# First expert layer of a two-layer network: biases carried in the fifth matrix pass, and the inner tile split before it is turned

### Which function is being tuned?

```python
def _L0_ffn_ref(x, scale, gate_w, gate_b, w1, b1, w2, b2):
    E, K, I = (16, 4, 192)
    ALPHA, LIMIT, EPS = (1.702, 7.0, 1e-05)

    def _swiglu(h):
        x_glu, x_lin = jnp.split(h, 2, axis=-1)
        x_glu = jnp.minimum(x_glu, LIMIT)
        x_lin = jnp.clip(x_lin, -LIMIT, LIMIT)
        return x_glu * jax.nn.sigmoid(ALPHA * x_glu) * (x_lin + 1.0)
    ...
    g = t @ gate_w.T + gate_b
    vals, idx = jax.lax.top_k(g, K)
    ...
    h = jnp.einsum('th,ehf->tef', t, w1) + b1
    h = _swiglu(h)
    y = jnp.einsum('tei,eih->teh', h, w2) + b2
    out = jnp.einsum('teh,te->th', y, full_w) * K
    return x + out.astype(x.dtype).reshape(Bx, Sx, Hx)
...
    h = _L0_tok_ref(x, ...)
    h = h + _L0_attn_ref(_layernorm(h, axis=-1), ...)
    h = h + _L0_ffn_ref(_layernorm(h, axis=-1), ...)
    h = h + _L1_attn_ref(_layernorm(h, axis=-1), ...)
    h = h + _L1_ffn_ref(_layernorm(h, axis=-1), ...)
    return h
```

### What does the change do?

The first experts' loop is rewritten. The gathered tile gets two further planes of 64 columns, zero but for ones in two columns; the tail of the features is turned twice, once as low beside high, and once as high beside the ones. The fifth pass, which multiplied the tail by the low part of the tail weights, now has the ones meet two rows that hold the expert's bias in high and low parts; the product of the low tail and the low weights falls away with this, and so do the two bias passes of 64 rows and the pick tile that VectorE made for them. The gate is one Silu of ScalarE on 1.702 times the clipped half instead of a Sigmoid and a product, and its factor 1/1.702 is applied where the inner tile is split. The split into high and low is done before the turn, on rows (ScalarE and VectorE), so that TensorE turns four planes in fp32r instead of two in float32, and ScalarE copies all four out at once. The copy of the result out of PSUM moves from ScalarE to VectorE. ScalarE's order and the step in which each stage is done change. The biases are loaded and split as 32 single-row pieces behind the weights, in the routing part.

```diff
             for c in range(0, n, self.CH):
                 m = min(self.CH, n - c)
-                self.pieces.append((src[:, c:c + m], hi[:, c:c + m], lo[:, c:c + m], p, m))
+                self.pieces.append((src[:, c:c + m], hi[:, c:c + m], lo[:, c:c + m], slice(0, p), m))
+        self.whole = len(self.pieces)
+        for src, hi, lo, p0 in rows:
+            self.pieces.append((src, hi, lo, slice(p0, p0 + 1), src.shape[1]))
         self.stage = ctx.enter_context(nc.sbuf_tensor(f"{prefix}_stage", [P, self.SLOTS, self.CH], F32))
...
             j = k % self.SLOTS
             act.wait_ge(self.loaded[j], 16 * (k // self.SLOTS + 1))
-            self.nc.scalar.copy(hi, self.stage[0:p, j, 0:m]).then_inc(self.high, 1)
+            if k == self.whole:
+                act.wait_ge(self.low, self.whole)
+            self.nc.scalar.copy(hi, self.stage[p, j, 0:m]).then_inc(self.high, 1)
 
     def subtract(self, eng):
         for k, (src, hi, lo, p, m) in enumerate(self.pieces):
             eng.wait_ge(self.high, k + 1)
-            eng.tensor_tensor(lo, self.stage[0:p, k % self.SLOTS, 0:m], hi.bitcast(F32),
+            eng.tensor_tensor(lo, self.stage[p, k % self.SLOTS, 0:m], hi.bitcast(F32),
                               ALU.subtract).then_inc(self.low, 1)
 
...
-        nc.scalar.copy(rows[:, :, 2 * P:2 * P + D2], of[:, :, P:D]).then_inc(sig.sem, 1)
+        nc.scalar.copy(rows[:, :, 2 * P + D2:2 * D], of[:, :, P:D]).then_inc(sig.sem, 1)
 
 
 def row_lows(nc, src, parts, sig):
     for g, rows in parts:
         of = src[:, g:g + rows.shape[1], :]
-        for a, b, n in ((P, 0, P), (2 * P + D2, P, D2)):
-            nc.gpsimd.tensor_tensor(rows[:, :, a:a + n], of[:, :, b:b + n], rows[:, :, a - n:a].bitcast(F32), ALU.subtract
+        for a, high, b, n in ((P, 0, 0, P), (2 * P, 2 * P + D2, P, D2)):
+            nc.gpsimd.tensor_tensor(rows[:, :, a:a + n], of[:, :, b:b + n], rows[:, :, high:high + n].bitcast(F32), ALU.subtract
                                     ).then_inc(sig.sem, 1)
 
...
-        routing(nc, stack, io, pre, E, K_B, blocks, row_ids, table, own_row, [
+        routing(nc, stack, io, pre, E, K_B, blocks, row_ids, table, None, [
             (io["b_w1"].rearrange("p a n -> p (a n)"), W1[:, 0].rearrange("p a e n -> p (a e n)"),
              W1[:, 1].rearrange("p a e n -> p (a e n)")),
             (io["b_w2"].rearrange("p a n -> p (a n)"), W2[:, 0].rearrange("p a e n -> p (a e n)"),
-             W2[:, 1].rearrange("p a e n -> p (a e n)"))], True)
+             W2[:, 1].rearrange("p a e n -> p (a e n)"))], True,
+            [(io["b_bias"][e:e + 1, cols], W[ONE:ONE + 1, 1, 1, e, :], W[ONE + 32:ONE + 33, 1, 1, e, :], ONE)
+             for W, cols in ((W1, slice(0, 2 * HE)), (W2, slice(2 * HE, 2 * HE + D))) for e in range(E)])
...
-        pick = [sb(f"pick{j}", [64, P], F32R) for j in range(W_)]
-        X = [sb(f"X{j}", [P, 3, P], F32R) for j in range(W_)]
+        X = [sb(f"X{j}", [P, 8, D2], F32R) for j in range(W_)]
         own = [sb(f"own{j}", [P, 1], I32) for j in range(W_)]
-        xk = [sb(f"xk{j}", [P, 3, P], F32R) for j in range(3)]
-        hk = [sb(f"hk{j}", [P, 3, P], F32R) for j in range(3)]
-        glu, lin, sg = ([sb(f"{n}{j}", [P, HE]) for j in range(3)] for n in ("glu", "lin", "sg"))
-        h = [sb(f"h{j}", [P, 2 * P]) for j in range(3)]
+        xk = [sb(f"xk{j}", [P, 4, P], F32R) for j in range(3)]
+        hk = [sb(f"hk{j}", [P, 4, P], F32R) for j in range(3)]
+        hs = [sb(f"hs{j}", [P, 8, D2], F32R) for j in range(3)]
+        glu, lin, sg = ([sb(f"{n}{j}", [P, HE]) for j in range(2)] for n in ("glu", "lin", "sg"))
...
-                    nc.gpsimd.indirect_dma_start(X[j][:, :, :].rearrange("p a n -> p (a n)").bitcast(F32), None, io["rows_b"],
+                    nc.gpsimd.indirect_dma_start(X[j][:, 0:6, :].rearrange("p a n -> p (a n)").bitcast(F32), None, io["rows_b"],
                                                  bass.IndirectOffsetOnAxis(own[j][:, :], 0), bounds_check=ROWS - 1,
                                                  oob_is_err=False).then_inc(gathered[j].sem, 16)
...
         def _(act):
-            act.wait_ge(consts, 16)
-            act.wait_ge(setup, W_ + 5)
-            nc.scalar.copy(BR[0:E, :], stage[:, :]).then_inc(split, 1)
+            act.wait_ge(setup, W_ + 3)
 
             def step(it, u, there):
+                m = u + 2
+                if there(m):
+                    act.wait_ge(x_t.sem, x_t.now(it, m))
+                    if not among_first(it, m, 3):
+                        act.wait_ge(up.sem, up.now(it, m - 3))
+                    nc.scalar.copy(xk[m % 3][:, :, :], ps[:, XB + m % 2, :].rearrange("p (a n) -> p a n", a=4)
+                                   ).then_inc(x_c.sem, 1)
+                if there(u):
+                    act.wait_ge(cut_g.sem, cut_g.now(it, u))
+                    if not among_first(it, u, 2):
+                        act.wait_ge(hidden.sem, hidden.now(it, u - 2))
+                    nc.scalar.activation(sg[u % 2][:, :], glu[u % 2][:, :], ACT.Silu, scale=SLOPE).then_inc(gate.sem, 1)
                 m = u - 2
                 if there(m):
                     act.wait_ge(h_t.sem, h_t.now(it, m))
                     if not among_first(it, m, 3):
                         act.wait_ge(down.sem, down.now(it, m - 3))
-
-                    nc.scalar.copy(hk[m % 3][:, 0:3:2, :], ps[:, HB + m % 2, 0:2 * P].rearrange("p (a n) -> p a n", a=2)
-                                   ).then_inc(h_h.sem, 1)
+                    nc.scalar.copy(hk[m % 3][:, :, :], ps[:, HB + m % 2, :].rearrange("p (a n) -> p a n", a=4)
+                                   ).then_inc(h_c.sem, 1)
                 if there(u):
-                    act.wait_ge(cut_g.sem, cut_g.now(it, u))
+                    act.wait_ge(hidden.sem, hidden.now(it, u))
                     if not among_first(it, u, 3):
-                        act.wait_ge(hidden.sem, hidden.now(it, u - 3))
-                    nc.scalar.activation(sg[u % 3][:, :], glu[u % 3][:, :], ACT.Sigmoid, scale=1.702).then_inc(gate.sem, 1)
-                m = u + 2
+                        act.wait_ge(h_t.sem, h_t.now(it, u - 3))
+                    nc.scalar.activation(hs[u % 3][:, 5:7, :], thirds(lin[u % 2])[:, 0:2, :], ACT.Copy, scale=1.0 / SLOPE
+                                         ).then_inc(h_h.sem, 1)
+
+            passes(act, blocks, step, -2, 2)
+
+        @block.vector
+        def _(dve):
+            for t in (*X, *hs):
+                nc.vector.memset(t[:, :, :].bitcast(F32), 0.0).then_inc(cleared, 1)
+            dve.wait_ge(cleared, W_ + 3)
+            for t, ones in (*((t, 6) for t in X), *((t, 4) for t in hs)):
+                nc.vector.memset(t[:, ones, 0:D2:32].bitcast(F32), 1.0).then_inc(setup, 1)
+
+            def step(it, u, there):
+                if there(u):
+                    dve.wait_ge(up.sem, up.now(it, u))
+                    if not among_first(it, u, 2):
+                        dve.wait_ge(gate.sem, gate.now(it, u - 2))
+                    nc.vector.tensor_scalar(glu[u % 2][:, :], ps[:, UP + u % 2, 0:HE], 7.0, None, ALU.min).then_inc(cut_g.sem, 1)
+                    if not among_first(it, u, 2):
+                        dve.wait_ge(h_l.sem, h_l.now(it, u - 2))
+                    nc.vector.tensor_scalar(lin[u % 2][:, :], ps[:, UP + u % 2, HE:2 * HE], 7.0, 1.0, ALU.min, ALU.add
+                                            ).then_inc(cut_l.sem, 1)
+                m = u - 1
                 if there(m):
-                    act.wait_ge(x_t.sem, x_t.now(it, m))
-                    if not among_first(it, m, 3):
-                        act.wait_ge(up.sem, up.now(it, m - 3))
-                    nc.scalar.copy(xk[m % 3][:, :, :], ps[:, XB + m % 2, 0:3 * P].rearrange("p (a n) -> p a n", a=3)
-                                   ).then_inc(x_c.sem, 1)
-                m = u - 4
+                    dve.wait_ge(h_h.sem, h_h.now(it, m))
+                    nc.vector.scalar_tensor_tensor(hs[m % 3][:, 0:2, :], thirds(lin[m % 2])[:, 0:2, :], 1.0 / SLOPE,
+                                                   hs[m % 3][:, 5:7, :].bitcast(F32), ALU.mult, ALU.subtract).then_inc(h_l.sem, 1)
+                    dve.wait_ge(h_2.sem, h_2.now(it, m))
+                    nc.vector.scalar_tensor_tensor(hs[m % 3][:, 2, :], lin[m % 2][:, P:D], 1.0 / SLOPE,
+                                                   hs[m % 3][:, 3, :].bitcast(F32), ALU.mult, ALU.subtract).then_inc(h_l.sem, 1)
+                m = u - 3
                 if there(m):
-                    act.wait_ge(down.sem, down.now(it, m))
+                    dve.wait_ge(down.sem, down.now(it, m))
                     if not among_first(it, m, 3):
                         j = m % 3
-                        act.wait_ge(stored[j].sem, stored[j].now(it, m // 3 - 1))
-                    nc.scalar.copy(y[m % 3][:, :], ps[:, OUT + m % 2, 0:D]).then_inc(out.sem, 1)
-
```

(146 more changed lines are left out.)

### What did one profiled run look like?

The page is one execution under the profiler, slowest core; times in us unless marked ns, Lnnn a source line. Parts: engine busy times, 40 slices in busy tenths (PEclk is TensorE's granted clock), DMA queues, the critical chain, the costliest instruction groups (busy, mean ns, idle before and its releaser), DMA issues. The chain is left out here.

```text
span 4520.0 us, 62621 instructions
## 1 busy us (share of the span) xinstructions
PE 2811.1 (62%) x16610; PEld 2252.0 (50%) x16611; DVE 2916.8 (65%) x6645; ACT 1133.6 (25%) x2445; POOL 1649.1 (36%) x1823
## 2 busy tenths in 40 slices
PE   4656756666638699999981425253543425257999
PEld 3554545555434477777761324142432324146888
DVE  5676676667679766666655776858577675855222
ACT  2222222222220144444431121112211121112332
POOL 1222232222242244444424434343534534343443
PEclk8676676566665599999995656576766656567999
DMA  1101100110121133333321111020201102052221
GB/s 48 37 0 37 36 15 21 36 37 0 37 74 45 36 94 96 95 96 96 95 75 53 33 24 50 6 56 0 56 14 42 35 21 51 5 77 63 67 65 47
DMA packets 137561, 211.73 MB, mean 47 GB/s; under 512 B 33911, under 2 KB 99849, under 8 KB 137448
## 3 DMA queue, kind: packets, MB, share of 16 engines
q0 software_dynamic: 39168, 101.51, 8.7%
q1 hardware_dynamic: 98280, 109.14, 7.9%
HBM read 143.64 MB, written 71.63 MB: 48 GB/s over the span
## 5 line engine op out<-in xcount | busy, mean ns | idle before, releaser
L1266 POOL DMA_INDIRECT b_sb_X<-rows_b,b_sb_own x264 | 331.1, 1254 | 237.8 <-POOL b_sb_own L1263 226.2
L1762 POOL DMA_INDIRECT c_sb_e<-slot_rows,c_sb_ownslots x288 | 307.0, 1066 | 101.7 <-issue 85.5
L242 PE MATMUL c_ps<-c_sb_ident,c_sb_nb 128*128 128x128 f32 x192 | 49.4, 407 | 469.3 <-DVE c_sb_nb L235 342.2
L2116 PE MATMUL c_ps<-c_sb_WO,c_sb_t 128*128 128x192 f32 x128 | 50.3, 486 | 463.0 <-DVE c_sb_t L1962 463.0
L1371 PE MATMUL b_ps<-b_sb_W,b_sb_xk 128*128 x1320 | 302.7, 360 | 36.7 <-DVE b_sb_pick L1344 35.8
L125 PE MATMUL c_ps<-c_sb_pk,c_sb_W 128*128 128x512 f32 x960 | 267.6, 428 | 14.0 <-DVE c_sb_pk L272 14.0
L242 PEld LDWEIGHTS c_ps<-c_sb_ident,c_sb_nb 128*128 128x128 f32 x192 | 33.2, 206 | 482.9 <-DVE c_sb_nb L235 353.2
L2116 PEld LDWEIGHTS c_ps<-c_sb_WO,c_sb_t 128*128 128x128 f32 x128 | 26.1, 249 | 482.9 <-DVE c_sb_t L1962 466.4
L577 DVE SCALAR_TENSOR_TENSOR a_sb_acc<-a_sb_xin,a_sb_cols,a_sb_acc 128x992 f32<-128x992 f32 x216 | 244.9, 1180 | 12.0 <-ACT a_sb_acc L736 11.4
L1371 PEld LDWEIGHTS b_ps<-b_sb_W,b_sb_xk 128*128 128x128 f32 x1320 | 218.1, 190 | 65.9 <-issue 44.0
L1540 DVE TENSOR_TENSOR d_sb_hl<-d_ps,d_sb_hh 128x768 fp32r<-128x768 f32 x66 | 63.2, 957 | 271.8 <-ACT d_sb_hh L1523 271.8
(11 more groups left out here) (384 smaller groups left out, 8427.0 us busy)
## 6 DMA issues: line engine op xcount, KB each, us to landing
slot_rows<-b_sb_y SPq DMA_DIRECT2D x264, 96.0 KB, 1.6
a_sb_xin<-x SPq DMA_DIRECT2D x18, 780.0 KB, 6.2
rows_b<-a_sb_xs SPq DMA_DIRECT2D x16, 768.0 KB, 3.7
bw_stage<-b_w SPq DMA_DIRECT2D x36, 256.0 KB, 2.9
base<-a_sb_hb SPq DMA_DIRECT2D x16, 384.0 KB, 2.3
c_sb_hb<-base SPq DMA_DIRECT2D x16, 384.0 KB, 8.0
rows_d<-c_sb_hb SPq DMA_DIRECT2D x16, 384.0 KB, 2.8
rows_d<-c_sb_yh SPq DMA_DIRECT2D x16, 384.0 KB, 2.5
```

The source lines that it names most:

```text
L242: nc.tensor.transpose(ps[:, b0, g * P:(g + 1) * P], src[:, g, 0:P], ident[:, :])
L1266: nc.gpsimd.indirect_dma_start(X[j][:, :, :].rearrange("p a n -> p (a n)").bitcast(F32), None, io["rows_b"], bass.IndirectOffsetOnAxis(own ...
L1762: nc.gpsimd.indirect_dma_start(ye[u][r], None, io["slot_rows"], bass.IndirectOffsetOnAxis(own_slots[u][:, r:r + 1], 0), bounds_check=P * B ...
L2116: nc.tensor.matmul(out, t1[u][:, tok], WO[:, 0, :], start=True, stop=False)
```

### How fast was the old version?

| what | value |
|---|---|
| median of 3 runs | 4529.11 us (4521.36 to 4529.6) |
| profiled execution, own time | 4521.75 us |
| its span | 4520.0 us |
| busy share of the span: PE / DVE / ACT / POOL | 62% / 65% / 25% / 36% |
| block loop of the first experts, first row turn to last second product | 1546.8 to about 2355 us |
| largest idle time of ACT in that loop, all before one line (L1286) | 476.2 us, until the turn of the inner tile |
| mean granted TensorE clock, whole span | 0.736 |

### What happened to the run time?

The kernel now needs 3.9% less time.

The changed kernel takes 4353.07 us (median; 4347.79 to 4354.76) against 4529.35 us for the kernel before in the same runs. The ratio is 0.9613, with a 95% interval of 0.9596 to 0.9629: 176 us faster, where 92 us were forecast and 4415 us was the lower end of the range.

A forecast was written before the change was run, and what follows sets the result against it. TensorE bounds the block loop: 0.66 us saved less 0.27 us for turns gives 0.39, less 0.04 allowed gives 0.35 us over 264 blocks, 92 us. Predicted 4437 us, range 4415 to 4490, chance of faster 0.87.

The forecast's parts named there:

- What bounds the loop: Block loop: TensorE, busy 190.67 of 200 us, is the limit; a step costs its instructions from start to start, 2.88 us.
- the bias passes: Block loop step: removing both passes that add the biases, 0.37 and 0.29 us, was to save 0.66 us.
- The turns: Block loop step: eight planes turned by TensorE instead of five, at 0.09 us each, were to cost 0.27 us more.
- the 0.04 us set aside for turns that hide less: Block loop step: allowance of 0.04 us because eight turns following each other hide less, leaving 0.35 us gain.
- The hidden bias pieces: Routing part: loading and splitting the biases beside VectorE's long placing loop should be hidden there.
- The other engines: Block loop: VectorE about the same as 1.89 us a block, ScalarE estimated at 1.7; all stay below 2.5.
- circle of waits: Block loop: result copy, mixing, high part and next copies wait in a chain; with Silu table load, step 3.3 us.
- the slower end: Whole kernel: a 3.3 us step makes the loop grow by 110 us, to 4640 us; chance of slower 0.09.

### Why was the prediction wrong?

**What bounds the loop: right.** The forecast was that TensorE sets the pace of the block loop before and after, that one step (one block) costs what its instructions cost from start to start, that no other engine takes over, and that TensorE's pause at the end of an iteration of six steps stays. After the change TensorE was busy 188 of 200 us of the loop at a granted clock of 1.00, and a step's four groups of instructions follow each other without a pause that shows, 2.13 us in all. The pause was 0.85 us before and 0.82 after.

**The term that was mis-sized: the bias passes.** The change takes out two passes of 64 rows that added the biases. The forecast took them at 0.37 + 0.29 = 0.66 us a step, their distance to the next instruction, and kept 1.06 and 0.71 us for the two products, whose passes the change does not touch. This step failed, and it is the main cause of the outcome: the products fell to 0.89 and 0.61 us. A bias pass of 64 rows between passes of 128 costs more than its own place in the row of starts, because the overlap of weight load and pass is lost at each change between 128 and 64 rows. With the two products' share the two bias passes cost 0.66 + 0.17 + 0.10 = 0.93 us a step, 245 us over 264 blocks, and 0.06 us more in the turns behind them. Together this is 0.99 us; three more turns at 0.08 us take 0.24 of it, and 0.75 us is what a step gained. The proof is the kernel before with its bias passes widened to 128 rows by zeros, and nothing else changed: it took 4389 us instead of 4520, 131 us less (ratio 0.9709, 0.9679 to 0.9740), although it kept both bias passes, the old gate and the old turns. The other way round, one further zero pass of 64 rows in each product of the changed kernel brought the step from 2.13 to 3.12 us and the time to 4592 us; the same passes over 128 rows brought it to 2.41 us and 4406 us. The 0.71 us between the two steps, 187 us over 264 blocks, are the price of 64 rows instead of 128, with the same columns and the same number of passes. The totals differ by 186 us; the run with 64 rows, as profiled, lost some 26 us in a stretch at the lower granted clock of 0.50, and lacked pauses of 21 us in the loop that the other had. And it is the change of size that costs, not the 64 rows: in the mixing phase, at a granted clock of 0.50, passes of 496 columns follow each other every 0.41 us, 64 rows behind 64 as well as 128 behind 128, and one change between the two adds 0.31 us.

The Trainium skill, on the page "TensorEngine Tiling (Array Packing)", section "Key Properties", states: "Changing tiling mode (not just tile) drains the TensorE". The trace agrees with this: in each step of the kernel before the weight path paused 0.25 us ahead of the first 64-row load and 0.18 us ahead of the 128-row load behind it, some 0.10 us on each side of the second 64-row load, and neither of the two longer pauses is there in the kernel with 128-row bias passes.

It could have been read from the trace of before. The five passes of one first product started at 1919.02, 1919.30, 1919.46, 1919.64 and 1919.81 us and the bias pass behind them at 1920.08: some 0.17 us between passes in the middle, but 0.28 from the first to the second and 0.27 from the last to the bias pass. This adds up to the 1.06 us that the forecast took for the price of five passes.

**The turns: the direction right, the size a little off.** Eight turns were reckoned at 0.09 us each, 0.72 us; they took 0.63, 0.08 each. This has the same cause: with the bias passes over 128 rows, the five turns of the kernel before also fell from 0.45 to 0.39 us, 0.08 each, so the 0.09 held a part of the price of the bias pass ahead of them. With the 0.04 us set aside for turns that hide less, the miss in a step is 0.27 + 0.09 + 0.04 = 0.40 us: the 0.35 us forecast against the 0.75 us found.

**The hidden bias pieces: wrong.** The forecast was that the 32 single-row bias pieces in the routing part are hidden beside VectorE's placing loop. They stood beside it, but slowed it: with GpSimd and ScalarE at work on them VectorE got through 11 instructions in 10 us instead of 39, and the placing loop took 160 us instead of 144. With the pieces left out it took 144 us again, and the kernel 4321 us. This step cost 16 us of the gain, and the block loop started 23.6 us later in all: 4.8 us lie ahead of the placing loop, and 2.6 between it and the first row turn, where the kernel without the pieces has them too. The two misses pulled opposite ways: the block loop itself gained 193.6 us, so without the later start the forecast of 92 us would have been further off. The Trainium skill, on the page "GPSIMD Engine Reference", section "8. Key points", says that GpSimd shares its interfaces to SBUF with VectorE, and that they contend where VectorE's instruction is in a two-port mode or has two inputs in SBUF. VectorE did slow while GpSimd worked, 11 instructions in 10 us against 39, but no run here shows whether its compares are of either kind. The run that left the pieces out took ScalarE's copies and the transfers away with them, so the engine at fault is argued and not shown.

**The other engines and the circle of waits: as forecast.** ScalarE rose from 1.22 to 1.63 us a block (142.50 us in a stretch of 349 of its instructions, four to a block; 1.7 had been estimated), VectorE fell from 1.89 to 1.76 us a block and stayed below the step, and the slower end, a chain of waits of 3.3 us a step, did not come about. Silu took 367 ns where Sigmoid had taken 366, so no table load shows in the loop.

### What carries over to other kernels?

A narrow matrix pass between wide ones is not cheap: look at the weight loads' idle time ahead of it and behind it, and price its neighbours against a pass in the middle of a run of equal ones, not against their own distance to the next group. If a pass of 64 rows must stand among passes of 128, fill it up with zero rows first; here that one edit gave 131 us, where the whole rewrite gave 176. Several narrow passes can stand next to each other, as in the mixing phase, where only the change of size cost time. And work that is put "beside" a busy engine is hidden only if it leaves that engine's pace alone: compare how many instructions the busy engine gets through with it and without it.

### What did the runs show of the hardware that was not expected?

- More rows made a pass faster: two zero passes a step cost 0.99 us with 64 rows (step 3.12 against 2.13 us) and 0.28 us with 128 rows (2.41 us).
- A subtraction of GpSimd on one row of 384 elements took 1.02 us, one on 128 rows of 512 took 1.27 us.
- The pause of TensorE at the end of each loop iteration, put down to issue, is not a constant: 0.82 us each in the kernel after, 0.51 with the further 128-row passes, 1.52 (54.8 us in 36) in the kernel before with 128-row bias passes, and none that shows with the further 64-row passes. What sets it stays open.
